# Two-layer network: fp32 and fp32r matmuls become products of f16 pairs

**Trace summary.** How to read it: one execution, slowest core, us unless ns; L and a number is a source line. 1 busy time by engine, 2 the same in 40 slices (tenths; PEclk the granted TensorE clock), 3 DMA queues, 4 the chain that set the end, 5 groups by cost and what they waited for, 6 DMA issues and landing times.

```text
span 297.6 us, 4400 instructions
## 1 busy us (share of the span) xinstructions
PE 289.0 (97%) x1580; PEld 192.4 (65%) x1580; DVE 173.7 (58%) x267; ACT 120.7 (41%) x201; POOL 161.3 (54%) x185
## 2 busy tenths in 40 slices
PE   8898989999999999999999999989999999999995
PEld 6794547655656566565565645646587888788783
DVE  5696984648349684655645447779869511334303
ACT  1637744535532241645446454022066720245500
POOL 4878998355975202354444559510576592067640
PEclk9999999999999999999999999999999999999999
DMA  7993990880001121010111011200020001100003
GB/s 257 292 238 134 140 185 30 124 121 4 0 0 36 36 53 56 0 48 1 36 35 29 0 41 51 88 0 2 0 72 0 3 1 70 73 0 0 2 0 141
DMA packets 12037, 17.86 MB, mean 60 GB/s; under 512 B 880, under 2 KB 6768, under 8 KB 12016
## 3 DMA queue, kind: packets, MB, share of 16 engines
q1 hardware_dynamic: 6624, 12.23, 12.6%
q0 software_dynamic: 4960, 4.98, 11.2%
q10 hardware_dynamic: 432, 0.38, 0.4%
HBM read 20.46 MB, written 2.10 MB: 76 GB/s over the span
## 4 chain that ended last, share of the span: by engine, by line
PE 85%; DVE 9%; POOL 2%; ACT 1%; DMA 1%; issue 1%; DVEq 0%; POOLq 0%
PE bank L708 15%; PE bank L601 14%; PE bank L602 14%; PE bank L569 9%; PE bank L571 8%; PE bank L570 8%; PE bank L667 5%; PE bank L639 3%; PE bank L645 2%; PE bank L630 2%; PE bank L563 1%; PE bank L657 1%; PE bank L658 1%; DVE st L916 1%; DVE X L1089 1%; DVE uscan L1006 1%
## 5 line engine op out<-in xcount | busy, mean ns | idle before, releaser
L1206 POOL TENSOR_TENSOR hidl<-hid,hidh 128x512 f16<-128x512 f32 x28 | 32.6, 1169 | 48.1 <-ACT hidh L774 47.8
L601 PE MATMUL bank<-xh,gatew 128*128 128x512 f16 (+1 forms) x136 | 43.9, 342 | 0.5 <-DVE xl L943 0.3
L601 PE MATMUL bank<-xh,upw 128*128 128x512 f16 (+1 forms) x136 | 43.9, 341 | 0.0
L602 PE MATMUL bank<-xl,gatew 128*128 128x512 f16 (+1 forms) x136 | 43.8, 341 | 0.0
L602 PE MATMUL bank<-xl,upw 128*128 128x512 f16 (+1 forms) x136 | 43.8, 341 | 0.0
L1212 POOL TENSOR_TENSOR actl<-hid,acth 128x512 fp32r<-128x512 f32 (+1 forms) x22 | 28.6, 1306 | 25.9 <-ACT acth L781 25.7
L708 PE MATMUL bank<-downw,hidh 128*128 128x512 f16 x112 | 42.5, 379 | 0.0
L708 PE MATMUL bank<-downw,hidl 128*128 128x512 f16 x112 | 42.4, 379 | 0.0
L1114 POOL TENSOR_TENSOR root<-var,powers 128x4 f32<-128x4 f32 (+1 forms) x25 | 23.5, 942 | 25.5 <-DVE var L977 18.6
L1046 DVE SCALAR_TENSOR_TENSOR hid<-bank,early,silu 128x512 f32<-128x512 f32 x28 | 21.0, 751 | 19.2 <-PE bank L602 18.7
L855 ACT ACTIVATE silu<-bank,early 128x512 f32<-128x512 f32 x28 | 19.2, 686 | 31.9 <-PE bank L602 31.9
(11 more groups left out here) (161 smaller groups left out, 611.4 us busy)
## 6 DMA issues: line engine op xcount, KB each, us to landing
X<-in_x SPq DMA_DIRECT2D x7, 256.0 KB, 7.2
downw<-in_down POOLq DMA_DIRECT2D x2, 896.0 KB, 8.3
out_x<-X SPq DMA_DIRECT2D x7, 256.0 KB, 2.0
stage<-in_v SPq DMA_DIRECT2D x6, 256.0 KB, 2.6
stage<-in_mask SPq DMA_DIRECT2D x4, 256.0 KB, 6.1
gatew<-in_gate POOLq DMA_DIRECT2D x1, 1024.0 KB, 9.2
upw<-in_up POOLq DMA_DIRECT2D x1, 1024.0 KB, 14.0
stage<-in_weight SPq DMA_DIRECT2D x4, 256.0 KB, 2.5
```

The source lines that it names most:

```text
L601: pe.matmul(bank_of(key)[:, c], w, xh[b][:, k, c], start=(k == 0), stop=False)
L602: mm = pe.matmul(bank_of(key)[:, c], w, xl[b][:, k, c], start=False, stop=(k == KT - 1))
L1206: pool.tensor_tensor(hidl[:, n % FT, :], hid[:, n % UNITS, :], hidh[:, n % FT, :], ALU.subtract).then_inc(hid_lo, 1)
```

**Timings so far.**

| what | before |
|---|---|
| time, median of 3 runs | 299.64 us (299.32 to 299.69) |
| span of the profiled execution | 297.6 us |
| TensorE matmuls (PE) | 289.0 us busy, 1580 matmuls |
| VectorE (DVE) | 173.7 us (58%) |
| GpSimd (POOL) | 161.3 us (54%) |
| ScalarE (ACT) | 120.7 us (41%) |
| W2, fp32, 128x64 (L667) | 128 matmuls |
| z, fp32, 128x64 (L645) | 64 matmuls |
| Win, fp32, 128x64 (L630) | 64 matmuls |
| Silu of the small network, 128x512 (L847, ACT) | 684 ns each |
| f16 low part from fp32 and high part (L1206, POOL) | 1169 ns each |
| fp32 to fp32r conversion, 128x512 (L1034, DVE) | 427 ns each at best |
| ymini product, 128x512 fp32 in SBUF (L1004, DVE) | 783 ns each |

**Reference program.**

```
xn = layernorm(x)
# the small network, DIM = 64, DFF = 256
h = xn @ Win.T + bin
for each of 4 layers:
    y = silu(layernorm(h)); y = sconv(y); h = h + y * scl     # sconv: a complex decaying scan over 256 tokens
    y = silu(layernorm(h) @ W1.T + b1);   h = h + y @ W2.T + b2
small = layernorm(h) @ Wout.T + bout
# the ternary net, FF = 1792
hidden = silu(xn @ gate.T) * (xn @ up.T)
x = x + small + hidden @ down.T
xn = layernorm(x)
# layer 1, INTER = 1376, RANK = 128
P = xn @ U1;  H = P @ V1 + b1;  act = silu(H[:, :1376]) * H[:, 1376:]
x = x + xn @ masked(weight).T + bias + (act @ U2) @ V2 + b2
```

**Patch.** All matmuls but the transposes take f16 pairs. W1, Wout, U1, V1, U2, V2 and the masked weight are split into f16 instead of fp32r parts, and so are the activations they meet. Win, z and W2, which took fp32 in one matmul, take f16 parts: three matmuls each for Win and W2, two for z. The residual is carried times 64, so that the centring matrix and the ones are exact in f16 and the split weights are scaled by 64; the epsilon of the norm is scaled to match. `XT` and its copies are gone. ScalarE computes Silu twice per half in the small network (fp32 and f16), GpSimd subtracts for the low part, and VectorE splits the output of the scan. Tiles are overlaid otherwise in SBUF, and all position tables are new.

```diff
-        onesr = sb("onesr", [P, P], F32R)
+        winh, winl = sb("winh", [P, KT, DIM], F16), sb("winl", [P, KT, DIM], F16)
+        w2h, w2l = sb("w2h", [P, DEPTH, FH, DIM], F16), sb("w2l", [P, DEPTH, FH, DIM], F16)
+        centre = sb("centre", [P, DIM], F16)
+        ones = sb("ones", [P, P], F16)
...
-        U1h, U1l = sb("U1h", [P, KT * RANK], F32R), sb("U1l", [P, KT * RANK], F32R)
+        U1h, U1l = sb("U1h", [P, KT * RANK], F16), sb("U1l", [P, KT * RANK], F16)
...
@@ win, on TensorE
-                    pe.wait_ge(xt_copied, TPB * (b + 1))
+                    pe.wait_ge(xt_lo, TPB * (b + 1))
...
                         for k in range(KT):
-                            mm = pe.matmul(h[b][:, t, :], XT[:, k, t * P:(t + 1) * P], winT[:, k, :],
-                                           start=False, stop=False, skip_group_check=True)
+                            x_high, x_low = (part[b][:, k, t * P:(t + 1) * P] for part in (xh, xl))
+                            for lhs, rhs in ((x_high, winh), (x_high, winl), (x_low, winh)):
+                                mm = pe.matmul(h[b][:, t, :], lhs, rhs[:, k, :],
+                                               start=False, stop=False, skip_group_check=True)
@@ z
-                        mm = pe.matmul(h[b][:, t, :], ymini[b][:, t * P:(t + 1) * P], twocentre,
-                                       start=False, stop=False, skip_group_check=True)
+                        for part in (yh16, yl16):
+                            mm = pe.matmul(h[b][:, t, :], part[b][:, t * P:(t + 1) * P], centre[:],
+                                           start=False, stop=False, skip_group_check=True)
@@ w2
-                    pe.wait_ge(ff_ready[b], FH * (l + 1))
+                    pe.wait_ge(ffl_ready[b], FH * (l + 1))
...
-                            mm = pe.matmul(h[b][:, t, :], yff[b][:, half, t * P:(t + 1) * P],
-                                           w2T[:, l, half, :], start=False, stop=False,
-                                           skip_group_check=True)
+                            high, low = (part[b][:, half, t * P:(t + 1) * P] for part in (fh16, fl16))
+                            for lhs, rhs in ((high, w2h), (high, w2l), (low, w2h)):
+                                mm = pe.matmul(h[b][:, t, :], lhs, rhs[:, l, half, :],
+                                               start=False, stop=False, skip_group_check=True)
@@ ScalarE
-                elif kind == "xcopy":
...
-                    act.activation(XT[:, :, t * P:(t + 1) * P], src, ACT.Copy).then_inc(xt_copied, 1)
...
-                        act.activation(yff[b][:, half, :], bank_of(key)[:], ACT.Silu,
+                        act.activation(yff[b][half], bank_of(key)[:], ACT.Silu,
+                                       bias=col("b1", l * FH + half))
+                        act.activation(fh16[b][:, half, :], bank_of(key)[:], ACT.Silu,
                                        bias=col("b1", l * FH + half)).then_inc(ff_ready[b], 1)
@@ VectorE
+            def in_two(rows, high, low, signal):
+
+                emit(dve.tensor_scalar(high, rows, float(DIM), None, ALU.mult))
+                emit(dve.scalar_tensor_tensor(out=low, in0=rows, scalar=float(DIM), in1=high,
+                                              op0=ALU.mult, op1=ALU.subtract), signal)
...
-                        less_mean(winT, wsum[:, 0:KT], win_centred)
+                        less_mean(winT, wsum[:, 0:KT])
+                        emit(dve.tensor_copy(centre[:], twocentre), hold=False)
+                        in_two(winT, winh[:], winl[:], win_centred)
...
                     emit(dve.scalar_tensor_tensor(out=y, in0=u, scalar=col("scl", l), in1=turn,
-                                                  op0=ALU.mult, op1=ALU.mult), z_ready[b])
+                                                  op0=ALU.mult, op1=ALU.mult))
+                    emit(dve.tensor_copy(yh16[b], ymini[b]))
+                    emit(dve.tensor_tensor(yl16[b], ymini[b], yh16[b], ALU.subtract), z_ready[b])
@@ GpSimd
+                elif kind == "w1":
+                    _, b, l = step
+                    for half in range(FH):
+                        pool.wait_ge(ff_ready[b], FH * l + half + 1)
+                        pool.tensor_tensor(fl16[b][:, half, :], yff[b][half], fh16[b][:, half, :],
+                                           ALU.subtract).then_inc(ffl_ready[b], 1)
```

More of the change, by code:

```diff
@@ L141, in build_order @@
     place(XT_AT, [[("xt", 1, t)] for t in range(TPB)])
-    place(XCOPY_AT, [[("xcopy", 1, t)] for t in range(TPB)])
     place(W1_AT, [[("cast", "W1", i)] for i in range(DEPTH * DFF // D)])
@@ L175 @@
             (("xt", 1), ("codes", 1), ("first", 0, 0), ("norm", 3), ("load", 1), ("grow", 1)),
-            (("xt", 2), ("rows", 0), ("first", 0, 1), ("xcopy", 0), ("first", 1, 0), ("grow", 2), ("grow", 3)),
-            (("xt", 3), ("centre", 0), ("first", 1, 1), ("xcopy", 1), ("first", 2, 0), ("first", 2, 1), ("xcopy", 2),
-             ("first", 3, 0), ("first", 3, 1), ("xcopy", 3)))
+            (("xt", 2), ("rows", 0), ("first", 0, 1), ("first", 1, 0), ("grow", 2), ("grow", 3)),
+            (("xt", 3), ("centre", 0), ("first", 1, 1), ("first", 2, 0), ("first", 2, 1), ("first", 3, 0), ("first", 3, 1)))
 EARLY_GROWTHS = 4
@@ L203 @@
[L203 to L207, removed]
+LOAD_AT = (2.82, 4.52, 13.61, 14.0)
+GROW_AT = (0, 0, 0, 0, 0, 0.42)
+LN_AT = (0.18, 0.18, 0.54, 0.54, 0.92, 5.07, 6.15, 7.67, 9.23)
+TABLE_AT = (4.71, 4.71, 6.91, 10.98)
@@ new lines @@
+XT_AT = (7.16, 9.43, 9.43, 10.62)
+W1_AT = (10.97, 18.93)
+W2_AT = (11.86,)
+WOUT_AT = (28.62,)
+XBIAS_AT = (19.88, 36.91)
+MASK_AT = (49.45, 49.45, 51.09, 52.0, 57.51)
+U1_CAST_AT = (58.09,)
+V1_AT = (54.03, 57.45, 59.17, 60.07, 64.82, 69.38)
+U2_AT = (71.94, 72.28, 72.3)
+CHAIN_AT = ((2.26, 5.05, 7.97, 7.97, 10.94, 11.96, 14.87, 15.3, 16.32, 18.91, 20.93, 21.76, 22.67, 26.24, 28.13, 29.02, 29.81, 31.95, 34.49, 37.11, 38.48, 38.61, 42.21, 43.72, 45.46, 46.41, 48.21, 52.2, 53.15, 55.36, 55.8, 58.31, 60.53, 62.51, 63.78, 64.12, 68.67, 70.74, 72.07, 72.3, 74.56, 74.56), (12.96, 13.37, 15.52, 15.52, 18.8, 19.39, 23.42, 24.85, 26.39, 29.05, 30.04, 31.92, 34.39, 34.64, 35.3, 37.76, 37.82, 39.55, 43.51, 46.01, 46.75, 47.25, 50.31, 51.68, 53.21, 54.12, 56.29, 59.14, 61.57, 63.61, 64.81, 68.51, 70.35, 72.56, 73.56, 75.44, 78.2, 78.73, 81.11, 81.44, 82.94, 85.26))
@@ L210, in place_psum @@
+WMASK_AT = (72.38, 73.25, 77.95, 77.95)
+W_AT = (78.38, 82.24, 84.79, 85.05)
+LN1_AT = ((75.04, 76.14, 77.3, 77.3, 78.12, 78.43, 78.65, 78.67, 80.47, 81.81, 82.23, 82.23, 82.23), (83.76, 91.67, 94.35, 94.57, 95.9, 98.11, 98.4, 99.11, 99.29, 99.29, 101.89, 101.89, 101.89))
+YBIAS_AT = ((100.77, 100.84, 103.38, 104.07), (106.26, 118.71, 129.12, 129.28))
+V2_AT = (102.55,)
 def place_psum(order):
@@ L296, in two_layers @@
-        r5 = overlay([("xh1", KT * BT, F16), ("xl1", KT * BT, F16)], [("U2h", IT * RANK, F32R)])
-        r6 = overlay([(f"uscan{b}", BT, F32) for b in range(NBLK)],
-                     [(f"xs{b}", BT, F32R) for b in range(NBLK)])
+        W1h, W1l = sb("W1h", [P, DEPTH * DFF], F16), sb("W1l", [P, DEPTH * DFF], F16)
+        Wouth, Woutl = sb("Wouth", [P, D], F16), sb("Woutl", [P, D], F16)
+        winh, winl = sb("winh", [P, KT, DIM], F16), sb("winl", [P, KT, DIM], F16)
+        w2h, w2l = sb("w2h", [P, DEPTH, FH, DIM], F16), sb("w2l", [P, DEPTH, FH, DIM], F16)
@@ new lines, in two_layers @@
+        centre = sb("centre", [P, DIM], F16)
+        ones = sb("ones", [P, P], F16)
+        bc = sb("bc", [P, 2, D])
+        rowhl = sb("rowhl", [P, DEPTH + 1, DIM], F16)
+        r0 = overlay([("xh0", KT * BT, F16), ("xl0", KT * BT, F16), ("xs0", BT, F16), ("yh16_0", BT, F16),
+                      ("yl16_0", BT, F16), ("fh16_0", FH * BT, F16), ("fl16_0", FH * BT, F16)],
+                     [("yh0", KT * BT, F16), ("yl0", KT * BT, F16)])
+        r5 = overlay([("xh1", KT * BT, F16), ("xl1", KT * BT, F16)], [("U2h", IT * RANK, F16), ("Wh", KT * D, F16)])
@@ L301, in two_layers @@
+        r6 = overlay([("uscan0", BT, F32)], [("phigh", BT, F16)])
+        r7 = overlay([("uscan1", BT, F32)], [("plow", BT, F16)])
+        xs, yh16, yl16 = ([r0[f"{n}0"][:], sb(f"{n}1", [P, BT], F16)[:]] for n in ("xs", "yh16_", "yl16_"))
+        fh16, fl16 = ([r0[f"{n}_0"][:].rearrange("p (h n) -> p h n", h=FH), sb(f"{n}_1", [P, FH, BT], F16)[:]]
+                      for n in ("fh16", "fl16"))
         r1 = overlay([("gatew", FT * D, F16), ("upw", FT * D, F16)],
-                     [("V1h", FT * D // 2, F32R), ("V1l", FT * D // 2, F32R)])
+                     [("V1h", FT * D // 2, F16), ("Wl", KT * D, F16), ("V1gap", FT * D // 2 - KT * D, F16), ("V1l", FT * D // 2, F16)])
@@ L303, in two_layers @@
         r2 = overlay([("hidh", FT * BT, F16), ("hidl", FT * BT, F16)],
-                     [("yh1", KT * BT, F32R), ("yl1", KT * BT, F32R),
-                      ("acth", UNITS * BT, F32R), ("actl", UNITS * BT, F32R)])
```

(59 more changed lines are left out.)

36 lines of the change are left out of this document (4 added, 32 removed).

**Estimate beforehand.** The prediction took TensorE to bound the kernel, busy 289.0 us of a 297.6 us span. It summed 299.6 - 4.2 - 1 - 6.3 + 1, rounded down a little for the rebalanced places, to 288.5 us, range 282.5 to 296.5 us.

**Effect.** The kernel now needs 4.0% less time.

| | before | changed |
|---|---|---|
| time, median of 4 runs | 299.63 us (299.32 to 299.69) | 287.68 us (287.42 to 287.75) |
| ratio | | 0.9602, 95% interval 0.9588 to 0.9615 |
| span of the profiled execution | 297.6 us | 285.7 us |

A forecast was written before the change was run, and what follows sets the result against it.

The forecast's parts named there:

- fp32r to f16 in the products of 512 columns: On TensorE, 390 three-pass and W1/Wout matmuls start every 216 ns instead of 226 ns: 4.2 us less.
- The products with 64 columns: Win, z and W2 on TensorE: 256 fp32 products at 110 ns become 704 f16 at about 31 ns, 6.3 us less.
- The rival: Weight loads hold 64-column f16 products to 56 ns, 11.3 us more; about 306.5 us with gaps; chance of slower 0.12.
- The row additions: Ten row additions, together with 18 constants, may give another 1 us less on TensorE.
- New gaps: Longer small-network chain, some 4 us of latency in roughly 40 us a layer, adds at most 1 us of TensorE gaps.
- The new places: Rebalanced places of the steps: no size of their own, only the sum rounded down a little to 288.5 us.

**Why the prediction was right, and where its terms were not.**

The time of 287.68 us lies 0.8 us from the 288.5 us that were predicted. The direction and the bound were right: the kernel was bounded by TensorE and mostly still is, with TensorE 93% busy. Its work fell by 22.4 us, for the most part in the products with 64 columns (17.9 us, from the starts), and its waits took 10.4 us of that back. That the time was met so closely is luck: the saving in the 64-column products was 11.6 us larger than predicted, the new gaps 9.4 us larger, and the two nearly cancel.

- **fp32r to f16 in the products of 512 columns, predicted 4.2 us less.** Right. With these alone in f16 the kernel took 293.99 us, 5.7 us less. The surplus is that the fp32r matmuls from which 226 ns was read were among the quickest; those of V1 and U2 start 230 to 234 ns apart, and the averages over all 390 give an estimate of 5.7 us.
- **The products with 64 columns, predicted 6.3 us less.** This is the main cause of the lighter load on TensorE, and it was mis-sized by a factor near three. Records were taken for matmuls: an fp32 matmul has two records of 110 ns in this trace, as Win shows with 32 records for its 4 x 4 = 16 products a block. So 128 fp32 products, 28.1 us in all, became not 704 but 352 f16 ones. They start every 29 ns, as the columns allow, 10.2 us in all: 17.9 us less. TensorE's busy time fell from 289.0 to 266.6 us. In time the parts gave far less than their matmuls: Win, changed alone in the kernel before, 0.8 us of 4.2; W2, put back alone in the changed kernel, 2.7 us of 8.5; and z in f16 cost 3.8 us, by the same test. The rival, that weight loads hold these small products to 56 ns, did not come about. The Trainium skill (TensorE: Matmul & The Clock Gate, section Back-to-back issue gap) gives the gap for an isolated matmul at the full clock as N/2.4 + 2.5 ns, 29 ns at 64 columns, and the trace agrees; the same section's larger figure for streams with weight loads, 81 ns at 128 columns, it does not bear out, since such a stream starts every 56 ns here.
- **The row additions, predicted 1 us less together with the constants.** Not borne out: from the start of the f16 matmul before the row addition to the start of the matmul behind it, it is 0.33 us in both kernels (58.20 to 58.53 us before, 93.94 to 94.27 us now), and so at seven of the ten places before. That is next to nothing gained. What the 18 constants gave was not measured apart.
- **New gaps, predicted 1 us.** Wrong, 10.4 us: TensorE's waits grew from 4.7 to 15.1 us. The prediction priced the copy and the subtraction of z on VectorE at 1.2 us, by rows that hardly show an operation beside them (427 ns at best for a conversion, 783 ns for a product), and held that 4 us more a layer would fit. They take 2.8 us (medians 1.26 and 1.52) when GpSimd's new subtraction for W2 runs at the same time. With W2 alone back in fp32, and that subtraction so gone, they take 0.43 and 0.69 us, the waits at z fall from 7.3 to 1.7 us, and 8.5 us of extra matmuls cost only 2.7 us (290.42 us). With z alone back in fp32 the kernel takes 283.90 us, 3.8 us less than the changed one, with 5.2 us more matmuls. So z in f16 saves TensorE 5.2 us and costs it more than that in waits (all waits fall from 15.1 to 7.0 us when it is back in fp32).
- **The new places, not priced except by rounding down.** With the changed kernel's work and the old places the time is 316.10 us: W2 waits 20.3 us for GpSimd, and the mean granted clock is 0.951. The change without its places would have been a loss of 5.4%. The other half, the new places under the work of the kernel before, was not run; there TensorE was not busy for 8.6 us in all, 4.7 us of it waits, so the places alone could not have given the 12.0 us.

By these terms the sum is 299.6 - 5.7 - 17.9 + 10.4 = 286.4 us, 1.3 us under what was measured. The terms need not add up exactly: Win alone, worth 4.2 us of matmuls, gave 0.8 us, because TensorE then idled 3.0 us for tokens from ScalarE and ran at the lower clock level behind it. Where the 1.3 us lie was not settled.

**What to carry to other kernels.**

Count operations in the program, not in the trace, before multiplying: the trace may hold more than one record of a matmul. When a dtype change shortens the bounding engine by adding small splits elsewhere, price each split as it runs beside its neighbours, and ask for each product whether the split pays; here W2 did (2.7 us), Win did by a little (0.8 us, measured in the kernel before), and z did not, so that leaving z in fp32 gave 283.90 against 287.68 us. Read a matmul's cost over a row of starts and not from one record, which may begin early. In a kernel whose engines follow fixed places, a new length of the chain needs new places, and with those of the old one the time can grow by more (28.4 us, waits and the lower clock behind them) than the change brings (12.0 us).

**What the runs showed of the hardware.**

- VectorE's copies from fp32 to f16 and its operations on two inputs in SBUF stretch where GpSimd's operations on tiles of 256 or 512 columns lie over most of them: 428 to 1261 ns for a 128x512 copy, 691 to 1524 ns for a subtraction, 752 to 1735 ns for a product of two inputs. Beside GpSimd's operation for the root (a few columns, L1125) a copy keeps its 0.43 us (62.43 us). Not all operations in SBUF stretch: the statistics of a tile (one input, L920) keep 0.69 us beside GpSimd's subtractions (184.32 and 185.27 us). Those with one input in PSUM keep their time too, also where GpSimd's subtraction lies over them from end to end (77.20 us): the gated product over 28 instances and the scaled norm over 18:

```profile
L1057 DVE SCALAR_TENSOR_TENSOR hid<-bank,early,silu x28: 749/751/752, 23.3 to 173.7; 128x512 f32<-128x512 f32 x28
```

```profile
L995 DVE TENSOR_TENSOR lno<-bank,root x18: 691/692/693, 29.8 to 192.2; 128x512 f32<-128x512 f32 x18
```

  The Trainium skill (GPSIMD Engine Reference, section Specifications) says that GpSimd's SBUF interfaces are shared with VectorE, with contention for VectorE operations in a mode that uses two ports or with two SBUF inputs. The trace agrees for those with two inputs; in which mode the copy runs, it does not show. The price here is a factor of 2.2 to 2.9, or about the same 0.83 us on top of each (1261 - 428 and 1524 - 691 ns), more like one wait than like a slower pace; that is inferred from these two differences.
- An fp32 matmul with 64 columns costs 220 ns, 7.6 times an f16 one (29 ns). The Trainium skill (FP8 and Floating Point Precision, section TensorE Precision Notes) has true fp32 in four passes; four times 29 ns would be an estimated 116 ns, and the measured 220 ns decides. An fp32 product in three f16 passes is thus 2.5 times cheaper here.
- With Win alone in f16, a single wait of 3.0 us up to 25.6 us was followed by the lower clock level: f16 matmuls of 512 columns started every 430 ns instead of 216 ns until 31.6 us. In one of ten executions of that kernel the mean granted clock stayed at 1.000.
- fp32r matmuls with 512 columns start every 225 to 235 ns, f16 ones every 216 ns. The record of an fp32r matmul behind an f16 one or a transpose begins early (0.03 us after the one before at 58.20 us), so its cost is read over both.
